# Storing only the used partitions of a products tile: four transfers of 16 partitions in place of one of 128

## The diff under test

The store of a main tile's products was one transfer of all 128 partitions of the buffer. It is now four transfers, each of the 16 used partitions of one band. The DRAM tensor shrinks to hold the used rows alone, `load_group` indexes the smaller tensor, and the semaphore of a buffer now counts four completions for a main tile (`stored` in place of `turns`). The tail tiles (2 of 50) are stored as before.

```diff
--- before.py
+++ after.py
@@ -137,7 +137,7 @@
     rows_d = [nc.dram_tensor(f"sampled_rows{p}", (PAIR * HW, C), F32).ap() for p in range(PAIRS)]
 
     table_d = [nc.dram_tensor(f"best_source{p}", (PAIR * HW, 1), F32).ap() for p in range(PAIRS)]
-    prod_d = [nc.dram_tensor(f"products{p}", (GROUPS * GROUP * P, W), F32).ap() for p in range(PAIRS)]
+    prod_d = [nc.dram_tensor(f"products{p}", (GROUPS * GROUP * ROWS * 8, W), F32).ap() for p in range(PAIRS)]
     prod_tail_d = [nc.dram_tensor(f"products_tail{p}", (8, H - GROUPS * GROUP * ROWS, W), F32).ap()
                    for p in range(PAIRS)]
     step_d = nc.dram_tensor("steps", (PAIRS, PAIR, LINE), F32).ap()
@@ -358,6 +358,11 @@
 
             return 16 * (g // slots + 1)
 
+        def stored(g):
+
+
+            return 16 * sum(4 if k % TILES < GROUPS * GROUP else 1 for k in range(g % 2, g + 1, 2))
+
         def rows_of(t):
             return [t * ROWS + y for y in range(ROWS) if t * ROWS + y in row_taps]
 
@@ -387,7 +392,10 @@
                 p, t = divmod(g, TILES)
                 sp.wait_ge(s_cb, g + 1)
                 if t < GROUPS * GROUP:
-                    sp.dma_start(prod_d[p][t * P:(t + 1) * P, :], cbuf[:, g % 2, :]).then_inc(s_cs[g % 2], 16)
+                    for y in range(4):
+                        row = (t * 4 + y) * 16
+                        sp.dma_start(prod_d[p][row:row + 16, :], cbuf[y * QUAD:y * QUAD + 16, g % 2, :]
+                                     ).then_inc(s_cs[g % 2], 16)
                 else:
                     row = (t - GROUPS * GROUP) * ROWS
                     sp.dma_start(prod_tail_d[p][:, row:row + ROWS, :].rearrange("o y w -> y o w"),
@@ -406,8 +414,8 @@
             def load_group(p, group):
 
                 last = p * TILES + min((group + 1) * GROUP, TILES) - 1
-                sp.wait_ge(s_cs[last % 2], turns(last, 2))
-                sp.wait_ge(s_cs[(last - 1) % 2], turns(last - 1, 2))
+                sp.wait_ge(s_cs[last % 2], stored(last))
+                sp.wait_ge(s_cs[(last - 1) % 2], stored(last - 1))
                 if p or group:
                     sp.wait_ge(s_free, group + p * (GROUPS + 1))
                 if group == GROUPS:
@@ -415,8 +423,8 @@
                                  prod_tail_d[p].rearrange("o y w -> o (y w)").rearrange("o (q i) -> q o i", i=N_TAIL)
                                  ).then_inc(s_pn, 16)
                     return
-                rows = prod_d[p][group * GROUP * P:(group + 1) * GROUP * P, :].rearrange(
-                    "(a s o) (h i) -> s h a o i", s=4, o=8, h=2)
+                rows = prod_d[p][group * GROUP * ROWS * 8:(group + 1) * GROUP * ROWS * 8, :].rearrange(
+                    "(a s o) (h i) -> s h a o i", s=2, o=8, h=2)
                 for r in range(2):
                     for h in range(2):
                         sp.dma_start(planes[2 * r + h:P:4, :].rearrange("q (o i) -> q o i", o=8), rows[r, h]
@@ -642,7 +650,7 @@
 
             def copy_products(g):
                 if g >= 2:
-                    act.wait_ge(s_cs[g % 2], turns(g - 2, 2))
+                    act.wait_ge(s_cs[g % 2], stored(g - 2))
                 act.wait_ge(s_conv, g + 1)
                 n = P if g % TILES < GROUPS * GROUP else 8 * ROWS
                 nc.scalar.copy(cbuf[0:n, g % 2, :], conv_v[0:n, :]).then_inc(s_cb, 1)
```

## The computation

```python
def _L0_conv_ref(feature, w_center, w_step, w_prob):
    n, c, h, w = feature.shape
    center = jnp.einsum('nchw,oc->nohw', feature, w_center)
    step = jax.nn.relu(jnp.einsum('nchw,oc->nohw', feature, w_step))
    prob = jax.nn.sigmoid(jnp.einsum('nchw,oc->nohw', feature, w_prob))
    offset = jnp.transpose(center * step, (0, 2, 3, 1)) * STRIDE
    ...
    th = jnp.minimum(jnp.round(gh[None] + offset[..., 0]), h - 1)
    tw = jnp.minimum(jnp.round(gw[None] + offset[..., 1]), w - 1)
    tgt = jnp.mod((th * w + tw).reshape(n, h * w).astype(jnp.int32), h * w)
    sample = jax.vmap(lambda idx: grid_flat.at[idx].set(grid_flat))(tgt).reshape(n, h, w, 2)
    gx = 2.0 * sample[..., 0] / (h - 1) - 1.0
    gy = 2.0 * sample[..., 1] / (w - 1) - 1.0
    ngrid = jnp.stack((gx, gy), axis=-1)
    sampled = _grid_sample_bilinear(feature, ngrid)
    proped = sampled * prob + feature * (1.0 - prob)
    return feature * prob + proped * (1.0 - prob)
```

## Where the time went without the edit

| | before |
|---|---|
| median of 3 runs | 2332.26 us (2331.29 to 2335.28) |
| the profiled execution: its time, its span | 2335.07 us, 2333.5 us |
| TensorE busy | 1804.6 us (77%) |
| VectorE busy | 1832.0 us (79%) |
| ScalarE busy | 1221.7 us (52%) |
| GpSimd busy | 347.9 us (15%) |
| moved by DMA | 874.74 MB, mean 375 GB/s |
| chain that ended last | DMA 31%, DVE 31%, PE 25%, issue 10%, SPq 2%, ACT 1% |

### One profiled run, no edit

The page is one execution under the profiler, slowest core; times in us unless marked ns, Lnnn a source line. Parts: engine busy times, 40 slices in busy tenths (PEclk is TensorE's granted clock), DMA queues, the critical chain, the costliest instruction groups (busy, mean ns, idle before and its releaser), DMA issues.

```text
span 2333.5 us, 27045 instructions
## 1 busy us (share of the span) xinstructions
PE 1804.6 (77%) x9000; PEld 1083.2 (46%) x9000; DVE 1832.0 (79%) x2822; ACT 1221.7 (52%) x1402; POOL 347.9 (15%) x303
## 2 busy tenths in 40 slices
PE   5889898958738789890188888788878888888886
PEld 3455455534425455450055555554445555454444
DVE  5654664489983476358899998999998999999998
ACT  3556555534415546560155555565555666655554
POOL 0000000000024344100156455520000000000000
PEclk9989999978879989995599999999999999999998
DMA  7989999978848999992589999999999999999996
GB/s 277 387 341 412 389 386 410 412 300 310 300 162 321 405 387 398 398 393 80 205 357 423 424 426 425 424 427 430 429 429 411 429 429 429 429 430 430 429 430 282
DMA packets 170233, 874.74 MB, mean 375 GB/s; under 512 B 23199, under 2 KB 77820, under 8 KB 118928
## 3 DMA queue, kind: packets, MB, share of 16 engines
q1 hardware_dynamic: 146160, 698.89, 74.4%
q10 hardware_dynamic: 14400, 163.85, 16.5%
q0 software_dynamic: 9568, 10.68, 1.5%
HBM read 516.95 MB, written 359.56 MB: 376 GB/s over the span
## 4 chain that ended last, share of the span: by engine, by line
DMA 31%; DVE 31%; PE 25%; issue 10%; SPq 2%; ACT 1%; DVEq 0%; POOL 0%; ACTq 0%; POOLq 0%
DMA fbuf<-sampled_rows 15%; DMA ring<-x 15%; PE ps_a L600 6%; DVE obuf L1138 6%; DVE obuf L1130 4%; PE ps_a L571 4%; PE ps_b L607 4%; PE ps_b L541 3%; DVE first_only L1138 3%; PE ps_a L551 3%; DVE zbuf L724 2%; PE ps_b L571 2%; DVE zbuf L718 2%; DVE first_only L1130 2%; PE ps_b L551 2%
## 5 line engine op out<-in xcount | busy, mean ns | idle before, releaser
L600 PE MATMUL ps_a<-ident,fbuf 128*128 128x128 f32 x2500 | 381.9, 295 | 302.8 <-DMA fbuf<-sampled_rows 162.3
L607 PE MATMUL ps_b<-ring,w_gt 128*128 128x400 f32 x1600 | 599.2, 521 | 5.1 <-ACT zbuf L677 5.0
L677 ACT ACTIVATE zbuf<-ps_b 128x800 f32<-128x800 f32 x400 | 329.2, 823 | 488.6 <-PE ps_b L607 479.6
L600 PEld LDWEIGHTS ps_a<-ident,fbuf 128*128 128x128 f32 x2500 | 288.2, 148 | 430.5 <-DVE obuf L1130 214.5
L607 PEld LDWEIGHTS ps_b<-ring,w_gt 128*128 128x128 f32 x1600 | 300.8, 198 | 251.8 <-ACT zbuf L677 87.1
L680 ACT ACTIVATE zbuf<-zbuf,mhalf 128x800 f32<-128x800 f32 x400 | 385.1, 963 | 13.0
L1130 DVE TENSOR_TENSOR obuf<-ps_a,ring 128x640 f32<-128x640 f32 x335 | 263.4, 819 | 38.8 <-PE ps_a L600 23.2
L658 ACT COPY fbuf<-ps_a 128x1024 f32<-128x1024 f32 x200 | 199.4, 1015 | 132.8 <-PE ps_a L571 132.8
L571 PE MATMUL ps_a<-first_only,mix 128*128 128x512 f32 x532 | 252.9, 608 | 0.0
L1138 DVE SCALAR_TENSOR_TENSOR obuf<-zbuf,obuf 128x3200 f32<-128x3200 f32 x67 | 234.0, 3492 | 6.8
L551 PE MATMUL ps_a<-ident,ring 128*128 128x128 f32 x1226 | 188.9, 283 | 63.9 <-DVE rest L730 63.9
(11 more groups left out here) (184 smaller groups left out, 1755.6 us busy)
## 6 DMA issues: line engine op xcount, KB each, us to landing
ring<-x SPq DMA_DIRECT2D x200, 1600.0 KB, 18.4
fbuf<-sampled_rows SPq DMA_DIRECT2D x100, 1600.0 KB, 24.0
sampled_rows<-fbuf SPq DMA_DIRECT2D x100, 1536.0 KB, 9.2
out<-obuf ACTq DMA_DIRECT2D x67, 1600.0 KB, 11.7
out<-first_only ACTq DMA_DIRECT2D x33, 1600.0 KB, 11.7
products<-first_only SPq DMA_DIRECT2D x96, 200.0 KB
first_only<-products SPq DMA_DIRECT2D x48, 200.0 KB, 6.8
obuf<-steps SPq DMA_DIRECT2D x24, 303.0 KB
```

Of the source, the lines that this page charges most:

```text
L600: mm = pe.transpose(flat[:, r * P:(r + 1) * P], sampled[:, j * PART + r, :], ident[:, :])
L607: mm = pe.matmul(ps_b[:, (j % 2) * 2 + h, 0:W], w_gt[:, :], f[:, j * HALF + h, :], start=True, stop=True)
L677: nc.scalar.activation(rows, ps_b[:, (j % 2) * 2:(j % 2) * 2 + HALF, 0:W], ACT.Sigmoid).then_inc(s_sg, 1)
```

## A guess before measuring

The DMA engines were taken to bound the kernel from 100 to 500 and 740 to 1000 us of the first pass. 2332 - 19 + 9 gave about 2322 us, moved to 2324 for completion work; range 2306 to 2345 us.

## On the chip

Change in run time: -0.51%.

| | before | after |
|---|---|---|
| median | 2332.56 us (2331.29 to 2335.28, 5 runs) | 2321.45 us (2319.27 to 2322.4, 5 runs) |
| ratio | | 0.9949, 95% interval 0.9934 to 0.9963 |
| span of the profiled execution | 2333.5 us | 2320.3 us |
| moved by DMA | 874.74 MB | 864.94 MB |
| product store of the last main tile issued at | 1025.6 us | 1012.8 us (first of its four issues), 1015.8 us (fourth) |

The account below looks back on a forecast made before the run.

Parts of the forecast that it names:

- The saving in the full stretches: First pass, 100 to 500 and 740 to 1000 us: about 73 tiles each save 0.26 us of DMA, 19 us.
- The added issues: Sync queue, three more issues a tile, 0.96 us; 38 of 96 tiles delay x loads, 37 us, a quarter counted: 9 us.
- The completion work of three more transfers, the last 2 us: Three added transfers a tile: completion work that no row prices, for which the forecast moved from 2322 to 2324 us.
- Slower, at 2350 us: Sync queue: all 37 us of issue reach the load of x, saving stays 19 us; slower by over 0.2% had chance 0.28.

## Looking back

### Why the prediction was right, and where its steps were off

The kernel took 2321.45 us, 0.9949 of the time before; 2324 us was forecast, between 2306 and 2345.

The main cause is the 102,400 bytes a tile that no longer cross full DMA engines. With one transfer of just the 64 used partitions, so the same bytes and no added transfer, the kernel took 2311.84 us, 0.9917 of the kernel before it: 19 us saved, and its last product store was issued at 1005.9 us in place of 1025.6 us. The split into four takes about 8 us of it back, and added time on the issuing queue is enough to explain that: with all 128 partitions stored by four transfers the kernel took 2338.14 us, 1.0033. Less 0.0083 and plus 0.0033 is 0.9950, the 0.9949 of the change.

**The saving in the full stretches: right.** The prediction counted 73 of the tiles at 0.26 us, 19 us, from the DMA share of 1.00 and 1.02 in two stretches of the first pass, and nothing for the tiles where the share was 0.70. The single transfer of the 64 used partitions measured 19 us (17 to 22 by its interval). All 96 stores at that price would have been 25 us, above the interval. And its trace shows where the gain is made: the product stores run ahead of those of the kernel before by 10.1 us at 483 us, still by 9.7 us at 732 us and by 19.7 us at the end of the pass, so the stretch with the share of 0.70 gave nothing. Bytes pay where the engines are full, and reading the share by stretch gave the size. The count of tiles was a little high: the two windows hold 40 and 27 product stores of main tiles, 67 and not 73, which is 17 us at that price.

**The added issues: right in sum, wrong in its terms.** The prediction took the least issue time seen, 319 ns, for each of three more issues, 0.96 us a tile, put it on four tiles in ten, and counted a quarter of these 37 us, 9 us. What the split costs is 8 us. But an issue of 16 partitions took 548 ns in the median, not 0.3 us, and up to 3 us; the product issues of the first pass add up in the trace to 300 us where they were 91 us, 2.2 us more a tile. Nor was it hidden in the steady cadence throughout: four issues of 5.36 us in all, at 335.66 us, ran right into the next store, where the queue used to have slack, and the tiles at which the product store runs straight into the next issue rose from 28 to 44 of 96, where the prediction had put 38. Against that, of the 209 us added only some 8 us reached the end, one part in 26, where the prediction's 9 us were one part in 10 of the 92 us that it had for all tiles; the queue's wait for ScalarE's copies, before the store of sampled rows, shrank from 267.9 to 114.8 us and took up much of it. The two errors, too little issue time and too large a share of it, cancelled, and that was luck.

**The completion work of three more transfers, the last 2 us: of a size that the trace allows, and not separated by any run.** The 16 completion packets of each added transfer are in the trace: 4608 more packets under 512 bytes, of 9 ns each on one of 16 engines, an estimated 2.6 us over the pass, and less where the engines have time to spare. But queue time alone is enough for the whole price of the split: with one transfer of the 64 used partitions, 1.03 us of met waits a tile on the sync queue, without any transfer, cost 8 us by the ratios (2319.02 us, ratio 0.9952, against 0.9917 without them), and 2.00 us cost 16 us (0.9984). Three bare issues (three times 302 ns is 0.91 us) would be as long as the first of these. And 64 more data packets a tile in a single transfer cost 1 us (ratio 0.9921), with room for some 5 us in the intervals. No run adds completion packets without issues, so how the 8 us divide between the two is open. The Trainium skill, page "DMA: Bandwidth & Descriptors", section "Anatomy of one DMA — SWDGE (gpsimd) path", says of DMAs issued from GpSimd on this chip that the semaphore write itself is essentially free. For these stores, issued by the sync queue, the trace agrees for one packet (9 ns), though 48 more of them a tile add up to the estimate above.

**Slower, at 2350 us, did not come, because of the slack.** For that, all the issue time of four tiles in ten had to reach the load of x. The runs with met waits on the queue show the price: about 8 us of the kernel's time for each microsecond on the queue in each of 96 tiles, so one part in 12 reaches the end. Why the long issues of the change count for less than that (8 us for 2.2 us a tile) was not tried. The prediction had it that issues are long because the transfers ahead are not done; the trace fits that, with a median issue of 0.77 and 0.99 us where the DMA engines are full and 0.42 us where their share is 0.69, but that a long issue costs less for this reason is only argued.

**What else could have made the gain, and did not.** Cutting the store into four alone, with all 128 partitions stored, made the kernel slower (ratio 1.0033, 1.0021 to 1.0044). The denser DRAM tensor did nothing: the four transfers of 16 partitions written to the old layout took 2319.6 us, ratio 0.9952.

### What to carry to other kernels

Bytes that nobody reads cost their full price only in stretches where the DMA engines are full: count the tiles there, not all of them. A split into more transfers costs time on the issuing queue, and here it cost the same for pieces of 25 KB and of 50 KB (8 us); so ask first whether the used rows can be made one regular pattern, as by reordering the columns of a weight, which here gave 19 us in place of 11. The Trainium skill, page "DMA: Bandwidth & Descriptors", section "Rules for kernel authors", has the same rule, to coalesce transfers under 64 KB into a larger one; here four transfers of 25 KB against one of 100 KB were 8 us of 2330.

### What the runs showed that was not expected

- The issue time of a product store does not follow its size: 302 ns at least for 16 partitions, 303 for 32 and 319 for 128, but 458 for the 64 partitions at a step of two, and 530 for those with each row in two pieces.
- A pass whose DMA engines show a share of 1.00 still loses to its issuing queue: 1.03 us of idle waits a tile cost 8 us, and 2.00 us cost 16 us, by the ratios. The Trainium skill, page "DMA: Bandwidth & Descriptors", section "Issuing engines are not separate DMA queues", calls the issue time of a sequencer "usually small relative to the DMA itself"; the trace of the kernel before agrees for one transfer, as the load of a group of products was issued in 0.63 us and had landed after 6.8 us, in the median. Yet 1.03 us more of queue time a tile cost two fifths of the 19 us that the bytes saved.
